# A graph network on one core: a gather ring of 8 groups, and one-hot tiles built four pairs at a time

## What was changed

The ring holds 8 groups instead of 4 in every gather pass; GpSimd, SyncE and the edge MLP's transposes run one round of 4 groups first, and then a loop over pairs of rounds. In the two convolutions VectorE first waits for all eight quads of one-hot tiles to be free, then writes four pairs with each instruction, as a comparison of two broadcast operands, without the weights. ScalarE multiplies the weights into one of the two tiles of each pair, pair by pair, and then releases the quad to TensorE.

```diff
+RING = 2 * R
...
-        self.ring = s.sb("ring", [P, R * J, width])
+        self.ring = s.sb("ring", [P, RING * J, width])
...
+        last = self.pairs_of_rounds(pool)
+        round_(0, 0, 0)
+        with pool.Fori(0, last) as i:
+            round_(R, i, RING * i + R)
+            round_(0, i + 1, RING * i + RING)
...
     def group(self, g):
-        return self.ring[:, ds((g % R) * J, J), :]
+        return self.ring[:, ds((g % RING) * J, J), :]
...
             take(dve, self.col_in, 16)
+            for b in range(QUADS):
+                take(dve, self.used[b])
...
+            shape = [P, 4, P]
             for b in range(QUADS):
-                take(dve, self.used[b])
-                for i in range(4 * b, 4 * b + 4):
-                    dve.tensor_scalar(self.hot_hi[:, i, :], k.ramp[:, :], self.hi[:, i:i + 1], None, ALU.is_equal)
-                    last = dve.tensor_scalar(self.hot_lo[:, i, :], k.ramp[:, :], self.lo[:, i:i + 1],
-                                             self.wt[:, i:i + 1], ALU.is_equal, ALU.mult)
-                last.then_inc(self.built[b], 1)
+                four = slice(4 * b, 4 * b + 4)
+                ramp = k.ramp[:, :].unsqueeze(1).broadcast_to(shape)
+                dve.tensor_tensor(self.hot_hi[:, four, :], self.hi[:, four].unsqueeze(2).broadcast_to(shape), ramp,
+                                  ALU.is_equal)
+                dve.tensor_tensor(self.hot_lo[:, four, :], self.lo[:, four].unsqueeze(2).broadcast_to(shape), ramp,
+                                  ALU.is_equal).then_inc(self.marked[b], 1)
             c(dve.drain())
...
-    def act_fetch_next(self, act, t):
+    def act_chunks(self, act, t):
 
         c0, n = self.chunks(act, t)
         with act.Fori(c0, c0 + n) as g:
             take(act, self.col_free)
             self.act_fetch(act, (g + 2).with_bounds(min_val=0, max_val=EROWS + T))
+            for b in range(QUADS):
+                take(act, self.marked[b])
+                for i in range(4 * b, 4 * b + 4):
+                    last = act.activation(self.hot_lo[:, i, :], self.hot_lo[:, i, :], ACT.Copy,
+                                          scale=self.wt[:, i:i + 1])
+                last.then_inc(self.built[b], 1)
...
-            dve.sem_inc(ga.used, R)
+            dve.sem_inc(ga.used, RING)
```

More of the change, by code:

```diff
@@ L344, in _ @@
                     c(dve.tensor_scalar(ti[:, 0:1], tmp[:, T - 1:T], float(R - 1), None, ALU.add))
-                    c(dve.tensor_single_scalar(k.total[:, 1:2], ti[:, 0:1], 2, ALU.arith_shift_right))
+                    c(dve.tensor_single_scalar(ti[:, 0:1], ti[:, 0:1], 3, ALU.arith_shift_right))
+                    c(dve.tensor_copy(k.total[:, 5:6], ti[:, 0:1]))
+                    c(dve.tensor_scalar(k.total[:, 1:2], ti[:, 0:1], 2.0, 1.0, ALU.mult, ALU.add))
                     c(dve.tensor_single_scalar(k.total[:, 0:1], k.total[:, 1:2], 2, ALU.arith_shift_left))
@@ L795, in __init__, with pairs_of_rounds, round_ @@
         self.k, self.table, self.width, self.slots = k, table, width, slot_src
-        self.ring = s.sb("ring", [P, R * J, width])
-        self.index = s.sb("index", [P, R * J], I32)
+        self.ring = s.sb("ring", [P, RING * J, width])
+        self.index = s.sb("index", [P, RING * J], I32)
         self.landed, self.used = k.sem("landed"), k.sem("used")
-        self.g_sem = [k.sem(f"group{r}_in") for r in range(R)]
-        self.i_sem = [k.sem(f"index{h}_in") for h in range(2)]
+        self.g_sem = [k.sem(f"group{r}_in") for r in range(RING)]
+        self.i_sem = [k.sem(f"index{h}_in") for h in range(RING // 2)]
         self.turns, self.sp_turns = k.sem("pool_turns"), k.sem("sp_turns")
+    def pairs_of_rounds(self, eng):
+        return eng.value_load(self.k.total[0:1, 5:6], min_val=2, max_val=GMAX // R)
     def pool(self, pool):
         hold = Hold(pool, self.turns)
-        n = pool.value_load(self.k.total[0:1, 1:2], min_val=1, max_val=GMAX // R)
-        with pool.Fori(0, n) as i:
-            for r in range(R):
+        def round_(first, turn, group):
+            for r in range(first, first + R):
                 if r % 2 == 0:
-                    hold(self.i_sem[r // 2], 16 * (i + 1))
-                hold(self.used, R * i + r + 1)
+                    hold(self.i_sem[r // 2], 16 * (turn + 1))
+                hold(self.used, group + r - first + 1)
                 for j in range(J):
@@ L821, in sync, with round_ @@
     def sync(self, sp):
[L822 to L827, removed]
+        def round_(first, turn, group):
+            for r in range(first, first + R):
+                sp.wait_ge(self.g_sem[r], 16 * J * (turn + 1))
                 sp.sem_inc(self.landed, 1)
                 if r % 2 == 1:
-                    self.load_index(sp, r // 2, (R * (i + 1) + r - 1).with_bounds(min_val=0, max_val=GMAX - 2))
+                    self.load_index(sp, r // 2, (group + RING + r - first - 1).with_bounds(min_val=0, max_val=GMAX - 2)
+                                    if group is not first else RING + r - 1)
+        last = self.pairs_of_rounds(sp)
+        for half in range(RING // 2):
+            self.load_index(sp, half, 2 * half)
+        round_(0, 0, 0)
+        with sp.Fori(0, last) as i:
+            round_(R, i, RING * i + R)
+            round_(0, i + 1, RING * i + RING)
         hold = Hold(sp, self.sp_turns)
-        for half in range(2):
-            hold(self.i_sem[half], 16 * (n + 1))
+        for half in range(RING // 2):
+            hold(self.i_sem[half], 16 * (last + (2 if half < RING // 4 else 1)))
     def group(self, g):
-        return self.ring[:, ds((g % R) * J, J), :]
+        return self.ring[:, ds((g % RING) * J, J), :]
 def tiles_loop(k, eng):
@@ L861, in __init__ @@
         self.ps = s.ps("pairs", [P, QUADS, 512])
-        self.built, self.used, self.bank_free = ([k.sem(f"{x}{b}") for b in range(QUADS)]
-                                                 for x in ("built", "used", "bank_free"))
+        self.marked, self.built, self.used, self.bank_free = ([k.sem(f"{x}{b}") for b in range(QUADS)] for x in (
+            "marked", "built", "used", "bank_free"))
         self.col_in, self.col_free, self.nil_ready, self.full, self.ch, self.stage_out = (k.sem(x) for x in (
@@ L1074, in _ @@
                 exponents(act.value_load(k.groups[0:1, 0:1], min_val=3, max_val=GMAX))
-                rows_of.act_fetch_next(act, 0)
+                rows_of.act_chunks(act, 0)
                 with act.Fori(1, T) as t:
@@ L1078, in _ @@
                     rows_of.act_store(act, t - 1)
-                    rows_of.act_fetch_next(act, t)
+                    rows_of.act_chunks(act, t)
                 rows_of.act_store(act, T - 1)
@@ L1597, in _ @@
             hold = Hold(dve, turns)
-            for sem in (ga.used, read):
-                dve.sem_inc(sem, R)
+            dve.sem_inc(ga.used, RING)
+            dve.sem_inc(read, R)
             c(dve.memset(tb[:, :, :], 0.0))
@@ L1614, in _ @@
                     slot = tb[:, ds(g % R, 1), :].rearrange("p r c -> p (r c)")
-                    hold(ga.used, g + 1 + R)
+                    hold(ga.used, g + 1 + RING)
                     hold(free, g + 1)
@@ L1629, in _, with turn_round @@
             hold = Hold(pe, pturns)
-            with pe.Fori(0, rounds(k, pe)) as i:
+            def turn_round(first, group):
                 for r in range(R):
-                    hold(ga.landed, R * i + r + 1)
-                    hold(read, R * i + r + 1)
+                    hold(ga.landed, group + r + 1)
+                    hold(read, group + r + 1)
                     for j in range(J):
-                        mm = pe.transpose(bt[:, r, j * P:(j + 1) * P], ga.ring[:, r * J + j, :], k.ident[:, :])
+                        mm = pe.transpose(bt[:, r, j * P:(j + 1) * P], ga.ring[:, (first + r) * J + j, :],
+                                          k.ident[:, :])
                     mm.then_inc(ga.used, 1)
+            last = ga.pairs_of_rounds(pe)
+            turn_round(0, 0)
+            with pe.Fori(0, last) as i:
+                turn_round(R, RING * i + R)
+                turn_round(0, RING * i + RING)
         @block.scalar
@@ L2085, in build @@
         k.upper, k.fold = m.sb("upper", [P, 1]), m.sb("fold", [P, CH])
-        k.total = m.sb("total", [P, 5], I32)
+        k.total = m.sb("total", [P, 6], I32)
         k.out = m.sb("layer_out", [P, T, D])
```

## The computation

```python
x = _layernorm(x + _L0(x, edge_index, ...))               # two graph attention convolutions, 4 heads of 32
x = _layernorm(x + _L1(x, src, dst, edge_weight, ...))    # sum of edge_weight * x over edges, two dense branches
x = _layernorm(x + _L2(x, edge_index, ...))               # attention with 8 heads of 16, feed-forward
x = _layernorm(x + _L3(x, src, dst, ...))                 # an MLP on every edge, mean per node

# one convolution of L0 (gat_conv), called twice
h = (x @ W).reshape(N, H, C)
e = leaky_relu(alpha_s[src] + alpha_d[dst], 0.2)
e_exp = exp(e - segment_max(e, dst)[dst])
alpha = e_exp / (segment_sum(e_exp, dst)[dst] + EPS)
out = segment_sum(h[src] * alpha[:, :, None], dst) + bias
```

## The kernel as it stood

| | |
|---|---|
| time, median of 3 (lowest to highest) | 14857.82 us (14855.86 to 14871.84) |
| profiled execution, its own time | 14859.56 us |
| profiled execution, span | 14857.7 us |
| VectorE busy | 8840.8 us (60%) |
| GpSimd busy | 7345.4 us (49%) |
| TensorE busy (matmuls) | 3929.0 us (26%) |
| ScalarE busy | 2052.1 us (14%) |
| mean granted TensorE clock | 0.657 of full speed |

### Profiler output for the unedited kernel

One profiled execution on the slowest core, in us unless ns is written; L12 is line 12 of the kernel. 1 busy time (PEld: TensorE's weight loads), 2 busy tenths in 40 slices (PEclk: granted clock), 3 DMA queues, 4 the chain that ended last, 5 costly groups with the idle time before them and its releaser, 6 DMA issues. The chain is left out here.

```text
span 14857.7 us, 142921 instructions
## 1 busy us (share of the span) xinstructions
PE 3929.0 (26%) x15301; PEld 2326.8 (16%) x15400; DVE 8840.8 (60%) x23707; ACT 2052.1 (14%) x5095; POOL 7345.4 (49%) x7734
## 2 busy tenths in 40 slices
PE   2011122222221222223278100000042222227773
PEld 1001111111221111112234100000021111112221
DVE  7663666677756666667610477777752333336785
ACT  0410111111110111111100000000000000005693
POOL 0104655555546655555200377777705777770132
PEclk9998556666665566666699555555565555558997
DMA  0011333333333333334265144444403333336673
GB/s 2 11 22 36 68 78 78 81 79 82 82 67 68 79 78 77 81 79 86 59 231 193 44 105 105 106 105 107 107 7 95 105 106 105 105 105 202 193 219 97
DMA packets 1266613, 1386.42 MB, mean 93 GB/s; under 512 B 499716, under 2 KB 936810, under 8 KB 1253640
## 3 DMA queue, kind: packets, MB, share of 16 engines
q0 software_dynamic: 276128, 650.85, 17.7%
q1 hardware_dynamic: 498024, 404.65, 9.5%
q10 hardware_dynamic: 492416, 330.48, 9.2%
HBM read 1009.61 MB, written 375.70 MB: 93 GB/s over the span
## 5 line engine op out<-in xcount | busy, mean ns | idle before, releaser
L813 POOL DMA_INDIRECT ring<-gat_table,index x3424 | 3323.0, 970 | 2376.2 <-DVE prod L994 1383.7
L813 POOL DMA_INDIRECT ring<-kv_table,index x1712 | 1738.8, 1016 | 533.5 <-issue 508.2
L813 POOL DMA_INDIRECT ring<-b_table,index x1712 | 1619.4, 946 | 603.5 <-issue 591.1
L1006 DVE TENSOR_REDUCE acc<-prod 128x132 f32<-128x660 f32 (+1 forms) x1284 | 1709.3, 1331 | 5.0
L916 PE MATMUL pairs<-hot_lo,hot_hi 128*128 128x128 f32 x6272 | 1082.3, 334 | 868.4 <-DVE hot_lo L895 867.4
L1066 ACT ACTIVATE p<-x 128x20 f32<-128x20 f32 (+1 forms) x1284 | 288.5, 225 | 7176.5 <-DVE x L1012 7176.5
L910 PE MATMUL pairs<-nil 128*128 128x512 bf16 x686 | 342.8, 599 | 3493.9 <-ACT dstage L946 3446.4
L916 PEld LDWEIGHTS pairs<-hot_lo,hot_hi 128*128 128x128 f32 x6272 | 965.2, 235 | 1013.6 <-issue 1002.2
L994 DVE TENSOR_TENSOR prod<-ring,p 128x528 f32<-128x528 f32 (+1 forms) x1284 | 919.2, 716 | 305.3 <-ACT e L1068 281.0
L895 DVE TENSOR_SCALAR hot_lo<-ramp,lo,wt 128x128 f32<-128x128 f32 x3136 | 1087.9, 348 | 0.0
L1886 PE MATMUL e<-r,fc 128*128 128x512 f32 x1712 | 893.3, 625 | 281.6 <-ACT r L1898 129.9
(11 more groups left out here) (340 smaller groups left out, 7948.6 us busy)
## 6 DMA issues: line engine op xcount, KB each, us to landing
tb<-kept SPq DMA_DIRECT2D x856, 256.0 KB, 2.9
dense_weights<-dstage ACTq DMA_DIRECT2D x196, 1024.0 KB
mat<-dense_weights SPq DMA_DIRECT2D x98, 1568.0 KB, 6.2
kept<-tb ACTq DMA_DIRECT2D x432, 256.0 KB, 2.1
ring<-gat_table,index POOLq DMA_INDIRECT x3424
running<-run POOLq DMA_DIRECT2D x432, 64.0 KB, 2.9
ring<-kv_table,index POOLq DMA_INDIRECT x1712
ring<-b_table,index POOLq DMA_INDIRECT x1712
```

The costliest lines, as they stand in the source:

```text
L813: pool.indirect_dma_start(self.ring[:, at, :], None, self.table, bass.IndirectOffsetOnAxis(self.index[:, at:at + 1], 0)).then_inc(self.g_s ...
L1006: return dve.tensor_reduce(acc[:, :], prod[:, :, :].rearrange("p s c -> p c s"), AX.X, ALU.add)
```

## On the chip

The edit saved 6.4% of the run time.

The changed kernel takes 13918.01 us (median of 8 runs, 13902.94 to 13925.55) against 14864.35 us for the kernel before beside it (median of 8, 14855.86 to 14871.84): a ratio of 0.9363, 95% interval 0.9353 to 0.9373, or 946 us less. The profiled execution of the changed kernel spans 13922.3 us. The gain forecast was 1130 us.

What follows compares the result with a forecast made beforehand. GpSimd and VectorE bound the convolutions with nearly equal floors, 44.1 and 44.4 us; waits ahead, uneven tiles and late exponents gave 46.7 a tile, 11.5 less over 98 tiles, about 1130: 13730 us, 8 in 10 between 13570 and 13960.

Steps and rivals of the forecast that it cites:

- Who sets the pace: Convolution passes: GpSimd and VectorE take turns waiting; with 8 groups GpSimd's floor is 58.2 - 14.1 = 44.1 us a tile.
- VectorE's floor: Convolution tiles: VectorE's time without landing waits, 58.2 - 9.6 = 48.6 us, becoming 44.4 with the lighter building.
- Building: VectorE's one-hot tiles in the convolutions: sixteen comparisons at 0.65 us take 10.4 us a tile instead of 14.6.
- ScalarE's multiplications: Convolutions: 32 a tile at 0.25 us, 8 us in all, starting about 3 us behind VectorE; half a microsecond lost.
- The waits put ahead: VectorE's eight waits before building in each convolution tile: about half a microsecond added to its floor.
- Uneven tiles: Convolution tiles sorted by degree: full ones bound by GpSimd, sparse ones by VectorE, costing 1 to 2 us a tile.
- The other passes: The two gather passes outside the convolutions: run on as before.

## Afterwards

### Why the prediction was nearly right, and where it fell short

The kernel became 946 us faster (14864.35 to 13918.01 us); 1130 us faster was forecast, with 13570 to 13960 us as the range, so the measured time lies near its slow end. A tile of 128 nodes, of which the two convolution passes have 98, took 58.87 us before and 49.05 after; 46.7 was forecast. The main cause is the deeper gather ring in these two passes. With 4 groups GpSimd filled the ring while VectorE built one-hot tiles and then stood still, and afterwards VectorE waited for groups to land. With 8 groups VectorE's landing waits fell from 940.8 to 98.8 us. With the ring alone the kernel took 710 us less; with the building by fours alone it took 266 us less, and the landing waits stayed at 940.2 us.

- **Who sets the pace.** The forecast said that GpSimd and VectorE wait in turn, and that with 8 groups GpSimd needs 44.1 us a tile. It needs 44.0, and the forecast of what moves and why was right. That VectorE's floor, its time a tile without waits for groups, would be nearly equal to that was wrong.
- **VectorE's floor: the step that failed.** The forecast took the old tile less its landing wait, "58.2 - 9.6 = 48.6". But before each weighing (the multiplication of a group's rows by its exponents) VectorE needs ScalarE's exponents. In the kernel before, 482 of 856 weighings waited for them; the other 374 did not, and every one of these came right after a wait for a landing, during which the exponents were made. Two groups of one tile of the kernel before show both cases, `es` being the first reading of the next group:

```profile
3050.68 0.17 DVE L1131 TENSOR_TENSOR es<-ring,ad 128x16 f32<-128x16 f32 x1
...
3051.42 0.71 DVE L994 TENSOR_TENSOR prod<-ring,p 128x528 f32<-128x528 f32 x1 [0.57 <-ACT e L1068]
...
3058.59 0.18 DVE L1131 TENSOR_TENSOR es<-ring,ad 128x16 f32<-128x16 f32 x1 [1.62 <-SPq L828]
...
3058.82 0.71 DVE L994 TENSOR_TENSOR prod<-ring,p 128x528 f32<-128x528 f32 x1
```

With the data in the ring, 822 of 856 wait in the changed kernel. That exposes 2.02 us a tile after its first group (2.33 to 4.35), 198 us over 98 tiles, more than the 184 us by which the forecast missed. With the ring alone, and no new work on ScalarE, the exponent waits after the first group were 4.38 us a tile and the floor 51.62 - 0.97 = 50.65 us.

- **Building.** VectorE's building was forecast at 10.4 us a tile, from 0.65 us a comparison; it took 10.05, from 14.65. Right, and 0.4 us better. The Trainium skill, "VectorE: DVE Perf Modes", section on the TRN2 errata, gives (N + 151) / 0.96 ns for an fp32 tensor_tensor addition, 691 ns at 512 elements; the trace's comparisons agree, with means of 684 and 718 ns, while the starts are 0.60 to 0.65 us apart. The same page's perf-mode tier table gives fp32 tensor_scalar twice the rate of tensor_tensor; no run here shows that rate apart from the cost of each instruction: a quarter of the instructions (16 tensor_tensor instead of 64 tensor_scalar) took 10.05 us instead of 14.65.
- **ScalarE's multiplications.** For the weights, which ScalarE now multiplies in, half a microsecond a tile was forecast as lost; it was 1.18. They were put at 0.25 us each, starting about 3 us behind VectorE. The forecast's own rows give more: ScalarE's fetch of the next edges begins at 3029.46, 4.1 us after the first comparison at 3025.32, and its row is 2.76 us long, which was left out. In one tile of the changed kernel 32 took 9.46 us, 0.30 each, and they began 6.8 us behind, 0.12 us after the row of the fetch (there 2.45 us long) ended. With the multiplications taken out the first wait fell back to 0.20 us a tile and the kernel to 13791 us, 109 less than the changed kernel's estimate for that chip. The Trainium skill, "ScalarE: Activation LUTs", rules for kernel authors, budgets about 0.3 us an instruction and 0.83 ns an element, which gives an estimate of 0.41 us at 128 columns; the mean row of 388 ns agrees with that as the length of one. In sequence they start 0.30 us apart.
- **The waits put ahead.** VectorE now waits for all eight quads of one-hot tiles before it builds. Half a microsecond was forecast for that; the gap before the building grew by 0.74. It hardly matters: with seven of the eight waits moved back into the loop, the gap shrank by 0.71 and the tile by 0.09, because VectorE then waits for ScalarE.
- **Uneven tiles.** 1 to 2 us a tile were set aside for full tiles bound by GpSimd. The landing wait left is 1.03 us a tile, and nearly all of it is in the first tile of each pass (45.6 and 44.9 us), where it was 47.6 and 45.5 before. So the size was about right, but partly by luck: the forecast had taken this wait away with the rest, and the allowance put it back.
- **The other passes** run on as forecast: the attention pass's gathers were 1738.8 us busy before and 1746.1 after, the edge MLP's 1619.4 and 1619.3.

### What to carry to other kernels

When two engines wait for each other in turn, a floor may not be found by subtracting one wait: look which shorter waits (here 0.57 us for exponents) run under it, and count how often they will stand alone. A deeper ring pays where the consumer has a long stretch in which it takes nothing, up to the point where the consumer is the slower engine. Work moved to a third engine costs by when that engine gets to it, DMA issues before it included (here 6.8 us after the first comparison). An experiment whose time comes out as expected still needs its trace: when the waits were moved back into the loop, most of the 67 us gained came from a pass that was not edited.

### What the runs showed of the hardware

In the attention pass some gathers are longer than the usual 0.95 us on GpSimd: 232 of 1712 took over 1.2 us in the changed kernel, 227 in the kernel before, and 100 in the kernel with seven of the eight waits moved back into the loop. Every one of these, in all three, overlapped both VectorE's multiplication of ring rows by the exponents and its reduction of the products that give the scores. Of the gathers under 0.97 us, 11% in the changed kernel and 21% in the one with the waits moved overlapped the first, 23% and 37% the second. That the overlap causes the length was not tested, and nothing shows why the trace of one kernel has fewer of them. The gathers of that pass were 69 us shorter there in all than in the changed kernel, half a per cent of the whole.
